# One-hot tables and payload products laid out with the blocks innermost

### What is the reference?

```python
h = jnp.maximum(_layernorm(x, axis=-1), 0.0)
# layer 0 (4 heads of 256)
xp = (h @ W).reshape(N, H, C)
a_src = jnp.einsum('nhc,hc->nh', xp, att_src)
a_dst = jnp.einsum('nhc,hc->nh', xp, att_dst)
e = leaky_relu(a_src[src] + a_dst[dst], 0.2)      # with self loops
alpha = softmax of e over the edges of one dst
out = segment_sum(xp[src] * alpha[:, :, None], dst)
x = x + relu(out.reshape(N, H * C) + bias)
# layer 1: the edges are summed by src
h1 = jnp.maximum(_layernorm(x, axis=-1), 0.0) @ W1
e = exp(-leaky_relu(al[src] + ar[dst], 0.1))
x = x + elu(segment_sum(e[:, None] * h1[dst], src) / (segment_sum(e, src) + 1e-5))
```

### What does the change do?

The tables `windows` and `spots`, one line each, are made once as full tables `window_of` and `spot_of`. In `of_window`, `at_spot` and `parts` the 14 blocks of a chunk are the last dimension instead of the first one after the partition. The per-block values of a chunk are broadcast along a middle dimension. `pack_runs` reads its stationary and moving operands with a step of 14 elements of two bytes. `w_prod`, an unread output, shares memory with `last_bc`.

```diff
--- before.py
+++ after.py
@@ -223,7 +223,8 @@
         win16 = sb("win16", [EQ, LEN], BF16)
         sw_f = sb("sw_f", [EQ, LEN])
         pay_f = sb("pay_f", [EQ, LEN])
-        last_bc = sb("last_bc", [NWP, EPAD // PULL], BF16)
+        last_all = sb("last_bc", [P, EPAD // PULL], BF16)
+        last_bc = last_all[0:NWP, :]
         chunk = [sb(f"chunk{k}", [NWP, CW], BF16) for k in range(AHEAD)]
         mine = [sb(f"mine{k}", [NWP, CW], F16) for k in range(2)]
         running = sb("running", [NWP, CW], F16)
@@ -268,15 +269,15 @@
         way0 = sb("way0", [P, BLK])
         place_f = sb("place_f", [P, CB])
         place = sb("place", [P, CB], F16)
-        windows = sb("windows", [P, NWP], F16)
+        window_of = sb("window_of", [P, NWP, CB], F16)
         windows_i = sb("windows_i", [P, NWP], I32)
-        spots = sb("spots", [P, SPAN], F16)
-        of_window = [sb(f"of_window{k}", [P, CB, NWP], F16) for k in range(2)]
-        at_spot = sb("at_spot", [P, CB, SPAN], F16)
-        parts = [sb(f"parts{k}", [P, CB, 2, SPAN], F16) for k in range(2)]
+        spot_of = sb("spot_of", [P, SPAN, CB], F16)
+        of_window = [sb(f"of_window{k}", [P, NWP, CB], F16) for k in range(2)]
+        at_spot = sb("at_spot", [P, SPAN, CB], F16)
+        parts = [sb(f"parts{k}", [P, 2, SPAN, CB], F16) for k in range(2)]
         w_t = [sb(f"w1_t{k}", [P, D]) for k in range(2)]
         a_bc = sb("a1_bc", [P, 2, D])
-        w_prod = sb("w_prod", [P, D], BF16)
+        w_prod = last_all[:, 0:D]
         va = sb("va", [P, 2 * KC])
         va_rows = sb("va_rows", [2 * KC, P])
 
@@ -417,7 +418,7 @@
                 sp.dma_start(list_d[:, :].rearrange("(w s) o -> w (s o)", s=REGION)
                              [:, k * REGION // 2:(k + 1) * REGION // 2], empty[:, :]).then_inc(empty_out, 16)
             sp.wait_ge(last_out, 16 * EJ)
-            sp.dma_start(last_bc[:, :], last_d.rearrange("(o n) -> o n", o=1).to_broadcast([NWP, EPAD // PULL]))\
+            sp.dma_start(last_bc, last_d.rearrange("(o n) -> o n", o=1).to_broadcast([NWP, EPAD // PULL]))\
                 .then_inc(last_in, 16)
             for c in range(AHEAD):
                 load_chunk(c)
@@ -621,8 +622,8 @@
                 if first >= 1:
                     pe.wait_ge(runs_done, first)
                 for i in range(CB):
-                    last = pe.matmul(packed_at(c), of_window[c % 2][:, i, :],
-                                     parts[c % 2][:, i, :, :].rearrange("p k n -> p (k n)"),
+                    last = pe.matmul(packed_at(c), of_window[c % 2][:, :, i],
+                                     parts[c % 2][:, :, :, i].rearrange("p k n -> p (k n)"),
                                      start=i == 0, stop=i == CB - 1)
                 last.then_inc(packed_done, 1)
 
@@ -715,7 +716,7 @@
             def first_rows():
 
                 dve.wait_ge(last_in, 16)
-                then(dve.tensor_scalar(last_bc[:, :], last_bc[:, :], wid[0:NWP, :], 0.0, ALU.is_lt, ALU.add,
+                then(dve.tensor_scalar(last_bc, last_bc, wid[0:NWP, :], 0.0, ALU.is_lt, ALU.add,
                                        accum_out=first[:, :]), first_math)
                 then(dve.tensor_scalar(pull_f[:, :], order[0:NWP, :], first[:, :], None, ALU.add), first_math)
                 dve.tensor_copy(pull_idx[:, :], pull_f[:, :]).then_inc(pull_ready, 1)
@@ -799,24 +800,21 @@
                 first, end = group(c)
                 cols = slice(c * CB, (c + 1) * CB)
 
-                def along(line, n):
-                    return line.rearrange("p (b o) -> p b o", o=1).to_broadcast([P, CB, n])
-
                 def across(line, n):
-                    return line.rearrange("p (a n) -> p a n", a=1).to_broadcast([P, CB, n])
+                    return line.rearrange("p (a b) -> p a b", a=1).to_broadcast([P, n, CB])
 
                 if c >= 2:
                     dve.wait_ge(packed_done, c - 1)
-                then(dve.tensor_tensor(of_window[k][:, :, :], along(win_T[:, cols], NWP), across(windows[:, :], NWP),
+                then(dve.tensor_tensor(of_window[k][:, :, :], window_of[:, :, :], across(win_T[:, cols], NWP),
                                        ALU.is_equal), place_math)
                 dve.wait_ge(ranked, end)
                 then(dve.tensor_tensor(place_f[:, :], aux[0][:, (c - first) * CB:(c - first + 1) * CB], way[:, cols], ALU.mult), place_math)
                 then(dve.tensor_tensor(place[:, :], place_f[:, :], way0[:, cols], ALU.add), place_math)
-                then(dve.tensor_tensor(at_spot[:, :, :], along(place[:, :], SPAN), across(spots[:, :], SPAN),
-                                       ALU.is_equal), place_math)
-                then(dve.tensor_tensor(parts[k][:, :, 0, :], at_spot[:, :, :], along(high_T[:, cols], SPAN), ALU.mult),
+                then(dve.tensor_tensor(at_spot[:, :, :], spot_of[:, :, :], across(place[:, :], SPAN), ALU.is_equal),
                      place_math)
-                then(dve.tensor_tensor(parts[k][:, :, 1, :], at_spot[:, :, :], along(low_T[:, cols], SPAN), ALU.mult),
+                then(dve.tensor_tensor(parts[k][:, 0, :, :], at_spot[:, :, :], across(high_T[:, cols], SPAN), ALU.mult),
+                     place_math)
+                then(dve.tensor_tensor(parts[k][:, 1, :, :], at_spot[:, :, :], across(low_T[:, cols], SPAN), ALU.mult),
                      spread_done)
 
             def keep_run(c):
@@ -833,7 +831,7 @@
                 dve.wait_ge(a1_in, 16)
                 dve.wait_ge(w1_in[k % 2], 16 * (k // 2 + 1))
                 for j in range(2):
-                    then(dve.tensor_tensor_reduce(out=w_prod[:, :], in0=w_t[k % 2][:, :], in1=a_bc[:, j, :], scale=-1.0,
+                    then(dve.tensor_tensor_reduce(out=w_prod, in0=w_t[k % 2][:, :], in1=a_bc[:, j, :], scale=-1.0,
                                                   scalar=0.0, op0=ALU.mult, op1=ALU.add,
                                                   accum_out=va[:, j * KC + k:j * KC + k + 1]), va_scored)
 
@@ -858,8 +856,10 @@
                                           op0=ALU.mult, op1=ALU.add), consts)
             then(dve.memset(full[:, :], float(CAP)), consts)
             then(dve.memset(bases[:, 0:1], 0.0), consts)
-            then(dve.tensor_copy(windows[:, :], windows_i[:, :]), consts)
-            then(dve.tensor_copy(spots[:, :], iota[:, 0:SPAN]), consts)
+            then(dve.tensor_copy(window_of[:, :, :],
+                                 windows_i[:, :].rearrange("p (n o) -> p n o", o=1).to_broadcast([P, NWP, CB])), consts)
+            then(dve.tensor_copy(spot_of[:, :, :],
+                                 iota[:, 0:SPAN].rearrange("p (n o) -> p n o", o=1).to_broadcast([P, SPAN, CB])), consts)
             then(dve.tensor_scalar(shift[:, :], shift[:, :], float(WIN), None, ALU.mult), consts)
             then(dve.tensor_scalar(node0[:, :], wid[:, :], float(WIN), None, ALU.mult), consts)
             then(dve.tensor_scalar(nid_i[:, :], wid_i[:, :], WIN - 1, None, ALU.bitwise_and), consts)
```

### What does the profiler show before the change?

The page is one execution under the profiler, slowest core; times in us unless marked ns, Lnnn a source line. Parts: engine busy times, 40 slices in busy tenths (PEclk is TensorE's granted clock), DMA queues, the critical chain, the costliest instruction groups (busy, mean ns, idle before and its releaser), DMA issues. The chain is left out here.

```text
span 1873.2 us, 29133 instructions
## 1 busy us (share of the span) xinstructions
PE 1520.4 (81%) x11093; PEld 808.1 (43%) x11093; DVE 1224.9 (65%) x2821; ACT 448.9 (24%) x768; POOL 1032.1 (55%) x1062
## 2 busy tenths in 40 slices
PE   4797999987637777778877787637999999999996
PEld 2343544543324444444444444303555455555554
DVE  4999999998746777777777777724444444444442
ACT  3232332233001212221222122212222122222221
POOL 1121212121277777777777775077777777777740
PEclk9899899989858898898889889867999999999998
DMA  7232332232199999999999999299999999999971
GB/s 245 78 95 71 95 99 80 80 116 76 57 399 399 406 402 397 396 404 389 405 399 398 403 401 353 98 368 408 408 408 404 404 406 404 392 406 407 400 266 52
DMA packets 170583, 556.01 MB, mean 297 GB/s; under 512 B 32195, under 2 KB 37178, under 8 KB 170080
## 3 DMA queue, kind: packets, MB, share of 16 engines
q0 software_dynamic: 128128, 417.93, 57.0%
q1 hardware_dynamic: 38708, 122.21, 17.9%
q10 hardware_dynamic: 3600, 13.93, 2.0%
HBM read 547.51 MB, written 54.98 MB: 322 GB/s over the span
## 5 line engine op out<-in xcount | busy, mean ns | idle before, releaser
L1119 POOL DMA_INDIRECT ring<-layer_rows,idx x360 | 392.2, 1090 | 145.2 <-issue 102.4
L1689 POOL DMA_INDIRECT ring<-layer_rows,idx x360 | 370.3, 1029 | 109.7 <-issue 109.4
L600 PE MATMUL mm<-w_sb,hT 128*128 128x512 f32 x800 | 364.1, 610 | 0.0
L1249 PE MATMUL acc<-ring,weight 128*32 128x256 f32 (+1 forms) x3600 | 300.5, 445 | 4.4 <-DVE weight L1391 4.4
L1751 PE MATMUL acc<-ring,weight 128*32 128x512 f32 x1600 | 203.3, 627 | 36.7 <-ACT weight L1699 36.3
L600 PEld LDWEIGHTS mm<-w_sb,hT 128*128 128x128 f32 x800 | 153.7, 197 | 175.8 <-issue 175.8
L1249 PEld LDWEIGHTS acc<-ring,weight 128*32 128x32 f32 (+1 forms) x3600 | 143.6, 130 | 113.6 <-issue 62.8
L477 POOL CAST row_l<-asd 128x4 bf16<-128x4 f32 x25 | 4.7, 189 | 337.4 <-DVE asd L689 337.4
L1833 DVE TENSOR_TENSOR weight<-neg_al,ring 128x128 f32<-128x128 f32 x100 | 29.2, 292 | 233.3 <-DMA ring<-layer_rows,idx 198.3
L1356 DVE TENSOR_REDUCE highest<-wide 128x4 f32<-128x512 f32 x125 | 85.1, 681 | 146.7 <-PE wide L1203 145.8
L1783 PE MATMUL mm_l<-w_high,hT_high 128*128 128x512 f32 x400 | 166.0, 415 | 1.8 <-DVE y L1865 1.8
(11 more groups left out here) (278 smaller groups left out, 2316.4 us busy)
## 6 DMA issues: line engine op xcount, KB each, us to landing
layer_rows<-row_l ACTq DMA_DIRECT2D x25, 544.0 KB
layer_rows<-row_l SPq DMA_DIRECT2D x25, 544.0 KB, 6.7
x<-xb SPq DMA_DIRECT2D x25, 512.0 KB
x1t<-x SPq DMA_DIRECT2D x25, 512.0 KB, 8.9
xt<-in_x_dram SPq DMA_DIRECT2D x24, 512.0 KB, 5.6
xb<-in_x_dram SPq DMA_DIRECT2D x24, 512.0 KB
own<-layer_rows SPq DMA_DIRECT2D x24, 512.0 KB
out_dram<-y SPq DMA_DIRECT2D x24, 512.0 KB
```

Of the source, the lines that this page charges most:

```text
L600: last = pe.matmul(mm[k][:, f * HALF:(f + 1) * HALF], hT[k][:, c, :], w_sb[:, c, f * HALF:(f + 1) * HALF], start=c == 0, stop=c == KC - 1)
L1119: pool.indirect_dma_start(out=ring[:, t % 2, blocks(c), :][:, q, :], out_offset=None, in_=lines_of(table0), in_offset=bass.IndirectOffsetO ...
L1249: last = pe.matmul(acc[t % 2][k * n:(k + 1) * n, h, :], by[:, k, h, :], ring[:, t % 2, blocks(c), h * C:(h + 1) * C][:, k, :], start=c == ...
L1689: pool.indirect_dma_start(out=fetched(t, c)[:, q, :], out_offset=None, in_=lines_of(table1), in_offset=bass.IndirectOffsetOnAxis(ap=idx, a ...
```

### How fast was the old version?

| What | us |
|---|---|
| median of the runs | 1876.62 |
| span of the profiled execution | 1873.2 |
| VectorE busy, whole span | 1224.9 |
| TensorE matmul busy, whole span | 1520.4 |
| first stage, first projection matmul to last | 26.1 to 498.2 |
| VectorE busy from 0 to 550 us | 461.34 |
| TensorE matmul busy from 0 to 550 us | 432.78 |
| matmuls of `pack_runs` (L624), 392 in all, median of one | 0.210 |

### Faster or slower?

The kernel now needs 0.88% more time.

The change made the kernel slower: 1895.32 us (1894.34 to 1896.23, four runs) against 1877.27 us, a ratio of 1.0088 with a 95% interval of 1.0070 to 1.0106. The forecast was 1848 us. In the two profiled executions, which span 1894.9 and 1873.2 us, the difference is 21.7 us.

What follows compares the result with a forecast made beforehand. The prediction took VectorE and TensorE to hold the first stage almost in a tie. It summed 1876.6 - 45 + 15 to about 1848 us, between 1826 and 1877.

Steps and rivals of the forecast that it cites:

- both terms: First stage: 45 us gained as VectorE catches up after the heavy tiles, about 15 us given back by TensorE's strided packing reads.
- the four operations: VectorE's four changed operations: from about 1.15 ns an element to about 870 and 500 ns each, 50 us over 28 chunks.
- a single-chunk tile would stay at TensorE's 15.65 us: First stage: where one chunk falls on one tile, TensorE repeats every 15.65 us and the change leaves that period.
- The size, 45 us: First stage: the part of VectorE's 50 us saving expected to come through, by VectorE catching up after heavy tiles.
- roughly 75 us of the stage: First stage: the part of TensorE's 472 us, against about 395 at its own pace, put down to VectorE.
- the price of the strided reads: 392 packing matmuls, operands 28 bytes apart: one more microsecond a chunk, half hidden in TensorE's waits, about 15 us given back.
- the 2 us that it put on the larger constant tables: Early in the kernel: the two larger constant tables add 2 us, largely beside transfers.
- its case against the forecast: First stage: strided reads at 250 ns a pair, 78 us, keep TensorE beyond 472 us; about 1890 us; slower given 0.13.
- 395 us for TensorE alone: First stage: TensorE's time if all 25 tiles went at 15.65 us with three more chunks.
- the old stage: First stage before the change: TensorE takes 472 us from its first projection matmul to its last.
- the later stages move with the end of the first one: Stages after the first: they wait for its end and move with it; no size of their own.

### Why was the prediction wrong?

The prediction had the mechanism on both sides and sized both terms wrongly, the second by three times. The main cause of the measured outcome is TensorE's reading with a step of 28 bytes: the fourteen packing matmuls of a chunk went from 0.83 to 2.85 us, 28 x 2.02 = 57 us of work on the engine that already had no slack in a single-chunk tile. With the same VectorE operations but operands 4 bytes apart, by two blocks innermost instead of fourteen, they took 0.84 us, and the kernel took 1847.45 us instead of 1895.32.

- The prediction said that VectorE would run the four operations at the rate of its plain 16-bit operation, in about 870 and 500 ns, 50 us less in all. That was right: 878 and 508 ns, 50 us less busy. The way there was looser than it reads. Three of the four took 1.28 ns an element before, and only the largest 1.15; and the rate named, 1092 ns for 1792 elements, gives 853 and 409 ns if it is taken flat, 59 us in all. The 500 holds because an operation has a fixed part: 878 and 508 ns for 1400 and 672 elements are 0.51 ns an element and about 170 ns. The Trainium skill, Advanced Engine Details and Errata, 2x-1p Requirements, asks of the faster rate 16-bit types, an aligned start and a unit step in the most-minor dimension. By that rule the old operands, broadcast along the last dimension, missed it, and the trace agrees, at 1.15 ns an element before against 0.63 after for the largest. Two blocks innermost got the same 878 ns.
- It said that a single-chunk tile would stay at TensorE's 15.65 us, and that only the waits around the heavier tiles would shrink. That was right as a mechanism: with two blocks innermost the period was 15.67 us. The size, 45 us, was too large; that kernel gained 32 us (1879.87 to 1847.45). The prediction took roughly 75 us of the stage for VectorE's. TensorE's waits behind the start-up, after the first 60 us, were 40 us in all, and 18 of them were still there with two blocks innermost. In the traces TensorE waited 19 us less and was busy 11 us less (422.4 to 411.6 us), as less of its work ran at the lower clock.
- The step that failed is the price of the strided reads. It was put at one more microsecond a chunk, half of it hidden in TensorE's waits, 15 us given back. Measured: 2.02 us a chunk, and 48 us given back (1847.45 to 1895.32). Of the 57 us of reads, 18 went into waits that the faster VectorE had left (57.1 to 39.1 us), a third and not a half. Against that stands a cost that the prediction did not have: behind the stepped packing the granted clock fell to 0.50 without any wait of TensorE, and the projection matmuls took 370.6 us where they took 357.8 with the 4-byte step, 12.8 us more. Why the clock falls there was not tested further. The Trainium skill, Advanced Engine Details and Errata, SBUF Cachelines, speaks of 16-byte lines, at least two hits on a line for full performance, and a penalty where every access goes to another. By that rule a step of 28 bytes pays and one of 4 does not, and the traces agree: 2.85 against 0.84 us for fourteen pairs.
- The two terms as measured are a gain of 32 us and a loss of 48 us, 16 us slower together, where the prediction had 45 and 15. The direct comparison gave 18 us; the kernel before took 1877.27 us beside the change and 1879.87 beside the kernel with two blocks. The prediction's own sum, 1876.6 - 45 + 15, is 1846.6; its 1848 fits only with the 2 us that it put on the larger constant tables.
- The mechanism of its case against the forecast, strided reads that keep TensorE alone beyond the old stage, is what happened, and it was given a chance of only 0.13. That its 1890 us came near was in part luck. It had priced a pair of weight load and matmul at 250 ns; the pair took 191 ns (236.44 - 233.77 = 2.67 us for fourteen), 57 us in all and not 78. And its own numbers, 395 us for TensorE alone and 78 for the reads, make 473 us, hardly more than the 472 of the old stage. The stage took 485 us (27.2 to 512.7) with the cheaper reads: beside 395 + 57 it has 15 us of start-up waits, and about 19 us that twelve projection blocks lost at the lower clock.
- That the later stages move with the end of the first one held: the next stage's first matmul came 14.6 us later with the change, and 31 us earlier with two blocks innermost.

### What carries over to other kernels?

An operand's layout has two readers: before turning a tile around for the engine that writes it, price the step at which the other engine will read it, and ask whether that engine has slack once the first one is faster. Where one engine wants no broadcast in the last dimension and the other a short step, interleave as few items as give the fast rate; two 16-bit blocks, 4 bytes apart, gave VectorE all of it (878 and 508 ns) and cost TensorE next to nothing (0.84 us for 0.83). Where two engines are tied in a tile's period, take the saving from the waits that the faster engine can really remove, with start-up left out, and any new cost on the other engine at close to full price: here 48 of 57 us came through. Slower work on TensorE can also bring its lower clock, so look at the matmuls behind it as well.

### What did the runs show of the hardware that was not expected?

- The price of a 28-byte step in TensorE's 16-bit reads: fourteen pairs of a 100-column load and a 96-column matmul took 0.83 us with a step of 2 bytes, 0.84 at 4 bytes, 2.85 at 28 bytes in both operands, 2.70 in the stationary one alone and 2.60 in the moving one alone. Weight loads, from the line's own view (min/median/max in ns), first two blocks innermost, then fourteen:

```profile
L625 PEld LDWEIGHTS aux<-parts,of_window x392: 122/125/204, 77.8 to 468.5; 128*100 128x100 f16 x196
```

```profile
L625 PEld LDWEIGHTS aux<-parts,of_window x392: 254/278/288, 76.4 to 515.3; 128*100 128x100 f16 x196
```

- With the moving operand alone stepped, the median weight load took 144 ns, though the pair took as long as with a stepped load.
- Stepped reads can bring TensorE's lower clock with no wait at all. In 5.42 us of stepped packing of two chunks, with TensorE busy ahead of it at a granted clock of 1.00, the clock was 0.50 in the last 1.3 us, and the projection matmuls behind it took 9.14 us instead of 7.03. Packing of two chunks with a step of 4 bytes, 1.50 us, left them at 7.03.
- The stepped reads hardly slow with TensorE's clock. Right after a wait of 5.07 us in the kernel before, at a granted clock of 0.50, unstepped packing of a chunk took 1.43 us instead of 0.83, and the four transposes behind it 1.08 instead of 0.62:

```profile
162.05 1.43 PE L624 MATMUL aux<-parts,of_window 128*100 128x96 f16 x14
163.28 1.08 PE L590 MATMUL tp<-ident,ht 128*128 128x128 f32 x4
```

  Right after a wait of 7.53 us in a kernel that has only the new layout, written by VectorE in the old order, also at 0.50, stepped packing took its usual 2.85 us, though the transposes behind it took 1.04:

```profile
691.44 2.85 PE L624 MATMUL aux<-parts,of_window 128*100 128x96 f16 x14
694.10 1.04 PE L590 MATMUL tp<-ident,ht 128*128 128x128 f32 x4
```

- VectorE pays more for writing with a step than TensorE for reading. In the same kernel 16-bit outputs 28 bytes apart took about 4.4 to 4.5 ns an element (6210 ns for 1400, 3053 for 672) against 1.15 to 1.28 unstepped, some 3.3 ns more; TensorE's pair took 191 ns against 47 (0.66 us for fourteen), some 1.4 ns more a column of the 100-column load.
